# GpSimd's order in the first feed-forward units: rstd operations behind the low part instead of in front of it

### What does this kernel compute?

```python
x1 = x + (attention(ada_ln(x, cond), ada_ln(ctx, cond)) @ Wp + bp)
nx = layer_norm(x1) * gamma + beta
evidence = softmax((nx @ Wq2) @ (ctx @ Wk2).T / 16) @ (ctx @ Wv2)
combined = concat([nx, evidence, cond])
h = silu(combined @ e_w1 + e_b1)          # 3 experts x 512
routed = sum(softmax(combined @ router_W + router_b) * (h @ e_w2 + e_b2))
g = sigmoid(silu(combined @ gate_w1 + gate_b1) @ gate_w2 + gate_b2)
out = x1 + g * (routed @ out_w + out_b)
```

### What does the change do?

The two `power` groups leave the list that is placed behind `si` of units 1 and 2 and enter the shared order behind `hl` of the same units. Only GpSimd's list has these steps, so no other engine's order differs.

```diff
-            vector = {0: [("stats", 0)], 1: [("stats", 1), ("aggr", 0), ("power", 0)],
-                      2: [("stats", 2), ("aggr", 1), "par", ("power", 1)]}
+            vector = {0: [("stats", 0)], 1: [("stats", 1), ("aggr", 0)], 2: [("stats", 2), ("aggr", 1), "par"]}
+            pool_late = {1: [("power", 0)], 2: [("power", 1)]}
...
                 hidden_unit(("hh", m), ("hl", m))
+                add(*pool_late.get(m, ()), at=1)
                 add(*tensor.get(m, ()), at=1)
```

### What does the profiler show before the change?

How to read it: one execution, slowest core, us unless ns; L and a number is a source line. 1 busy time by engine, 2 the same in 40 slices (tenths; PEclk the granted TensorE clock), 3 DMA queues, 4 the chain that set the end, 5 groups by cost and what they waited for, 6 DMA issues and landing times.

```text
span 1437.1 us, 29049 instructions
## 1 busy us (share of the span) xinstructions
PE 1373.9 (96%) x10618; PEld 965.0 (67%) x10618; DVE 1078.3 (75%) x2292; ACT 823.2 (57%) x1675; POOL 489.5 (34%) x551
## 2 busy tenths in 40 slices
PE   6897999999999999999999999999999999998996
PEld 5455586776768677676867667676766767675665
DVE  5876687877868778787878778787877878785754
ACT  4454837566573756657374655738466574844542
POOL 6212325242432424243242424324242423423232
PEclk9998999999999999999999999999999999999999
DMA  9221020110202011010201101020111102010000
GB/s 296 48 72 45 8 53 19 34 40 14 59 9 54 17 34 41 18 54 9 66 5 34 41 22 49 11 64 5 35 39 27 44 11 64 5 34 19 2 16 15
DMA packets 67038, 55.06 MB, mean 38 GB/s; under 512 B 26832, under 2 KB 63312, under 8 KB 66896
## 3 DMA queue, kind: packets, MB, share of 16 engines
q1 hardware_dynamic: 52032, 35.32, 10.0%
q10 hardware_dynamic: 13072, 13.11, 3.1%
q0 software_dynamic: 1792, 4.78, 1.1%
HBM read 23.84 MB, written 8.62 MB: 23 GB/s over the span
## 4 chain that ended last, share of the span: by engine, by line
PE 73%; DVE 14%; issue 7%; ACT 4%; POOL 1%; DMA 1%; SPq 0%; DVEq 0%; ACTq 0%; POOLq 0%
PE H L1173 31%; PE S L1173 18%; PE O L1173 6%; PE S L1336 4%; DVE h L1138 3%; PE M L1173 3%; PE DN L1173 3%; DVE mx L1022 3%; DVE acc L1154 3%; PE S L1314 2%; DVE vw L1061 2%; PE M L1344 2%; DVE stats L874 1%; PE DN L1344 1%; ACT vw L792 1%
## 5 line engine op out<-in xcount | busy, mean ns | idle before, releaser
L632 POOL TENSOR_TENSOR hs<-h,hs 128x512 f16<-128x512 f32 x224 | 259.2, 1157 | 365.0 <-ACT hs L841 363.6
L1173 PE MATMUL H<-nx,w_n 128*128 128x512 f16 x1344 | 330.0, 382 | 3.6 <-DVE h L1138 3.5
L1173 PEld LDWEIGHTS H<-nx,w_n 128*128 128x128 f16 x1344 | 125.8, 98 | 126.8 <-DVE h L1138 10.1
L1138 DVE SCALAR_TENSOR_TENSOR h<-h,H 128x512 f32<-128x512 f32 x224 | 152.2, 679 | 76.5 <-ACT h L835 76.5
L841 ACT ACTIVATE hs<-h 128x512 f16<-128x512 f32 x224 | 141.2, 630 | 107.5 <-DVE h L1138 106.1
L1022 DVE TENSOR_REDUCE mx<-S 128x4 f32<-128x480 f32 x256 | 155.5, 649 | 52.2 <-PE S L1314 52.1
L1173 PE MATMUL H<-wt,vw 121*128 121x256 f16 x1344 | 184.7, 273 | 0.0
L1173 PEld LDWEIGHTS H<-wt,vw 121*128 121x128 f16 x1344 | 131.3, 98 | 65.1 <-issue 1.1
L1173 PE MATMUL S<-w_ev,ct 128*120 128x512 f16 (+1 forms) x768 | 161.5, 356 | 11.2 <-ACT probs L772 7.8
L772 ACT ACTIVATE probs<-S 120x512 f32<-120x512 f32 x256 | 143.9, 596 | 35.0 <-PE S L1336 33.0
L637 POOL TENSOR_TENSOR x1k<-gp,x1k 128x256 f32<-128x256 f32 x64 | 61.2, 956 | 299.8 <-DVE gp L1159 299.8
(11 more groups left out here) (213 smaller groups left out, 2184.6 us busy)
## 6 DMA issues: line engine op xcount, KB each, us to landing
qst<-feat SPq DMA_DIRECT2D x186, 64.0 KB, 2.0
xin<-in_x ACTq DMA_DIRECT2D x16, 512.0 KB, 4.3
out<-x1k SPq DMA_DIRECT2D x16, 512.0 KB, 2.9
kst<-kvx SPq DMA_DIRECT2D x372, 15.0 KB, 1.8
cin<-in_ctx ACTq DMA_DIRECT2D x16, 240.0 KB, 4.8
hs<-in_L_xcond_e_w POOLq DMA_DIRECT2D x4, 512.0 KB, 10.0
qst<-mth SPq DMA_DIRECT2D x16, 128.0 KB, 3.0
probs<-in_L_xcond_e_w SPq DMA_DIRECT2D x3, 512.0 KB, 10.2
```

Of the source, the lines that this page charges most:

```text
L632: nc.gpsimd.tensor_tensor(hs[:, 1, m, :], h32[:, m % 2, :], hs[:, 0, m, :], ALU.subtract).then_inc(g_hl, 1)
L1138: nc.vector.scalar_tensor_tensor(h32[:, m % 2, :], h32[:, m % 2, :], 1.0, HB[m % 2][:, :], ALU.add, ALU.mult)\
L1173: mm = nc.tensor.matmul(bank, lhsT, rhs, start=first and n == 0, stop=last and n == len(pairs) - 1)
```

### How long did it take before?

| what | value |
|---|---|
| median of 3 runs | 1439.15 us (1438.07 to 1439.37) |
| the profiled execution: its time, its span | 1438.93 us, 1437.1 us |
| TensorE busy | 1373.9 us (96%) |
| VectorE busy | 1078.3 us (75%) |
| ScalarE busy | 823.2 us (57%) |
| GpSimd busy | 489.5 us (34%) |
| mean granted clock of TensorE | 0.991 |
| ScalarE's tanh (L835) waiting for GpSimd's low part (L632) | 7.2 us in 14 waits |
| GpSimd's `power` (L596) waiting for VectorE's `aggr` (L886) | 44.1 us in 18 waits, the longest 15.3 us |
| TensorE's `hid` waiting for VectorE's `si` (L1138) | 3.5 us in 15 waits |

### What was predicted before the run?

The prediction took VectorE to bound the first feed-forward units beside the row scores; the tanh's 0.5 us in some 14 pairs falls into slack, so the sum is 0 and the forecast 1438.8 us, range 1436.4 to 1440.8.

### Faster or slower?

Run time went up by 0.72%.

The kernel after the change takes 1448.74 us (median of 4 runs, 1447.73 to 1450.83) against 1438.64 us before, beside it: 10.1 us more, a ratio of 1.0072 with a 95% interval of 1.0056 to 1.0088. The profiled execution has a span of 1447.2 us against 1437.1, so the trace holds the whole loss. The granted clock is 0.992 against 0.991.

The account below looks back on a forecast made before the run.

Parts of the forecast that it names:

- where the bound lies: First feed-forward units beside the row scores: VectorE bounds the kernel, TensorE waits 0.22 us for unit 3's product, then leads.
- what the swap does to the semaphores: ScalarE's tanh of unit 3 stops waiting for GpSimd's low part of unit 1 and starts 0.5 us earlier, at 721.73.
- the 0.5 us: Earlier tanh in each of some 14 pairs; falls into slack because VectorE is busy until 723.30 in either order.
- 0.97: Tanh of unit 3, 0.46 us early for VectorE before, becomes 0.97 us early.
- about 0.4 us later: End of the rstd group for x against 720.99 before; the norm of x on ScalarE still comes later than that.
- The change removes nothing and adds nothing; it swaps GpSimd's order: On GpSimd, the low part of unit 1 runs first, near 719, and the rstd group for x behind it.
- the sum of 0: Effect on the path over some 14 pairs: 0, no change forecast, with a chance of 0.78 for the same.
- strongest way to the slower side: Second rstd group ahead of unit 3's low part, or low part beside VectorE work: 0.25 us a pair, 1443 us; slower 0.09.

### Why was the prediction wrong?

**The main cause.** VectorE's copy of 16 parameters per partition came to stand beside GpSimd's low part of unit 2, a subtraction of 1.16 us, and lasted until that low part ended: 1.00 us instead of 0.18, in 14 of 16 copies. The copy lies on the chain of waits, just ahead of the maxima and of the product of unit 3, for both of which TensorE waits. That made each pair 0.80 us longer, and the kernel 10.1 us. With a maximum over an axis of length one writing the same values at the same place, and GpSimd's changed order kept, the kernel took 1438.11 us, 0.9998 of before (0.9988 to 1.0007). With the copy itself kept but moved to a moment at which GpSimd is idle, it took 1437.59 us, 0.9996 of before (0.9986 to 1.0005).

**Right: where the bound lies.** The prediction had VectorE as the bound of the first hidden units, and TensorE behind it. After the change that is so still: the chain runs through VectorE until 729.38 us, and TensorE waits 0.22 us for the product as before. What TensorE loses shows just ahead of that, where its score matmuls wait 0.36 and 0.18 us for the maxima.

**Right: what the swap does to the semaphores.** The prediction said that the tanh of unit 3 would stop waiting for GpSimd and that this would bring nothing, as VectorE is busy beyond it. The waits, 7.2 us in 14, are gone, and the kernel with the changed GpSimd order and the copy replaced is within 0.1% of before: the 0.5 us did fall into slack. In that kernel the tanh ends 0.96 us ahead of VectorE's product, where 0.97 was predicted. The rstd group for x came later than before, and the norms that need it still started behind the tanh, at 726.77 us against the group's end at 726.33. Only the size of that delay was off: the group was to end about 0.4 us later, estimated from the 1.16 us of the low part that now runs first, but from the start of unit 2's product to the group's end it is 1.28 us after the change and was 0.65 before, 0.63 more. The slack took that too.

**Wrong: "The change removes nothing and adds nothing; it swaps GpSimd's order", and the sum of 0.** This step took VectorE's durations as fixed and looked only at who waits for whom. It followed the low part of unit 1 to ScalarE's tanh, and its sum had no term for the low part of unit 2, which comes sooner too. But starting GpSimd's work earlier also changes what VectorE runs beside. In the pair shown no GpSimd operation stands on the chain after the change either, as the prediction said; but one sets the length of a copy that does. Before, the copy met only the last 0.15 us of the low part of unit 1, which ended at 722.15 us:

```profile
722.00 0.18 DVE L893 COPY parc<-par 128x16 f32<-128x16 f32 x1
...
722.16 0.19 POOL L596 TENSOR_TENSOR vtmp<-mv,epsilon 128x2 f32<-128x2 f32 x1
```

The second row is the rstd group of the keys. It waits for the aggregation just ahead of the copy and stood between the copy and the next low part. With that group alone put back in front of the low part of unit 2, and the group of x left late, the copy took 0.14 us and the kernel 1438.23 us, 1.0000 of before (0.9991 to 1.0010).

**Named, but a third of its size.** The prediction put its strongest way to the slower side at 0.25 us a pair, 1443 us, with a chance of 0.09 for slower: either the second rstd group in front of unit 3's low part, or a low part beside other VectorE work. The second is what happened, with 0.80 us a pair. The first cost nothing in the pair shown: GpSimd still sat idle for 1.26 us ahead of unit 3's low part, until ScalarE's copy of that unit was done. Which VectorE work would be hit, and how, was not worked out, and 0.25 us was a guess. The trace of before had what a size could be taken from: a low part of 1.16 us, and the copy ending 0.03 us behind the one beside it.

The Trainium skill states a rule that fits this, in "SBUF — State Buffer", section "Who interferes with whom": GpSimd shares VectorE's second port pair, a VectorE copy in a two-port mode contends for it, whichever begins first holds the pair for its whole instruction and the other fully blocks, while a `tensor_reduce` never contends on trn2. The trace agrees on each point that it can show: the copy ends 0.03 us after the low part in three different places (722.18 after 722.15 before the change, 727.65 after 727.62 behind it, 723.17 after 723.14 where the copy was moved in the kernel before), and the reduction in its place takes 0.14 us beside one. That it is a port, which one, and whether this copy ran in a two-port mode, no run here shows.

### What carries over to other kernels?

Before an operation of GpSimd is moved, look up what VectorE runs beside it at its old and at its new place, not only who waits for its semaphore; a short copy on the path took nearly the length of the GpSimd operation here, 1.00 of 1.16 us. Such a wait was counted as busy time, so search for it by comparing min, median and max of the same operation, or its duration before and after, and not in the list of waits. The cure was cheap: another operation for the same values, or another moment, each gave back the whole 10 us here.

### What did the runs show of the hardware?

The same copy of 16 elements per partition took as long as the operation beside it made it: 0.14 to 0.17 us with GpSimd idle, 0.18 us when the low part had 0.15 us left, 0.53 us when it had 0.50 left, and 1.00 us when it had 0.97 left. It holds in every pair: in all 14 pairs after the change, and in all 14 of the kernel before with the copy moved into the low part, the copy ended 0.02 to 0.05 us behind the low part. In the kernel before it did so in 13 of 14; in the other it started 0.05 us behind the low part's end, and took 0.14 us.

Not every operation of VectorE is held. Beside a low part the two statistics took 0.75 us, the aggregation 0.25 us and the reduction 0.14 us, and in the same kernels the statistics took 0.74 and 0.75 us at other places. So a VectorE that is busy beside a busy GpSimd is not by that alone slowed; in this stretch only the copy was.
